# Two gated transformer blocks: the norm's constant added on VectorE, the power on GpSimd, and GpSimd's drains taken out

### What does this kernel compute?

```python
def _layernorm(x, axis=-1, eps=1e-05):
    m = jnp.mean(x, axis=axis, keepdims=True)
    v = jnp.var(x, axis=axis, keepdims=True)
    return (x - m) / jnp.sqrt(v + eps)

# _L0_ffn_ref: 8-bit activations, ternary weights; bitlinear after each norm
h = layernorm(x, ln1_g, ln1_b)
h = bitlinear(h, w1, b1)
h = jax.nn.gelu(h, approximate=False)
h = layernorm(h, ln2_g, ln2_b)          # hidden rows of 1024
h = bitlinear(h, w2, b2)
# _L1_xattn_ref: EPS = 0.001
norm = layer_norm(att + inputs, gamma, beta)
norm2 = layer_norm(att2 + norm, gamma, beta)
norm3 = layer_norm(ff + norm2, gamma, beta)
return jax.nn.relu(norm3)
# the whole
x = x + jnp.tanh(g_xattn[0]) * _L0_xattn_ref(_layernorm(x), ctx_1024, ...)
x = x + jnp.tanh(g_ffn[0]) * _L0_ffn_ref(_layernorm(x), ...)
x = x + jnp.tanh(g_xattn[1]) * _L1_xattn_ref(_layernorm(x), ctx_1024, ...)
x = x + jnp.tanh(g_ffn[1]) * _L1_ffn_ref(_layernorm(x), ...)   # 8 experts, top 2
```

### What was edited?

The multiply-add on the variance moves from GpSimd to VectorE (into `group_moments`, with a drain of its own). For the hidden rows it stays on GpSimd, and the power behind it waits for a semaphore in place of a drain. At the end of the third stage GpSimd's drains also become semaphore counts.

```diff
-            def rsqrt(dst, var, a, c, half, done):
-
-                pool.tensor_scalar(dst, var, a, c, ALU.mult, ALU.add)
-                pool.drain()
-                pool.tensor_tensor(dst, dst, half, ALU.pow).then_inc(done, 1)
+            def rsqrt(dst, var, half, done):
+
+                pool.tensor_tensor(dst, var, half, ALU.pow).then_inc(done, 1)
...
+            roots = itertools.count()
+
             def hidden_rstd(t, rows=1):
                 pool.wait_ge(f_sq, t + rows)
-                rsqrt(rstd2[:, t:t + rows], ysq[:, t:t + rows], 1.0 / H, LN_EPS, minus_half[:, 0:rows], f_rstd)
+
+                pool.tensor_scalar(rstd2[:, t:t + rows], ysq[:, t:t + rows], 1.0 / H, LN_EPS, ALU.mult, ALU.add
+                                   ).then_inc(var_made, 1)
+                pool.wait_ge(var_made, next(roots) + 1)
+                rsqrt(rstd2[:, t:t + rows], rstd2[:, t:t + rows], minus_half[:, 0:rows], f_rstd)
...
             def d_rsqrt(b, g, n):
 
                 pool.wait_ge(d_moments[g], 4 * b + n + 1)
-                rsqrt(rstd[:, GB + g, :], moments[:, GB + g, :, 1], 1.0, L1_EPS if n < 3 else LN_EPS,
-                      minus_half[:], d_rstd[g])
+                rsqrt(rstd[:, GB + g, :], moments[:, GB + g, :, 1], minus_half[:], d_rstd[g])
...
-            stage_end(pool, END_3)
-
-
-            pool.memset(strictly_lower[:], 1.0)
-            pool.memset(ones5[:], 1.0)
+
+            pool.sem_inc(stage_done, 1)
+            wait_alone(pool, stage_done, 5 * END_3)
+
+
+            pool.memset(strictly_lower[:], 1.0).then_inc(r_const, 1)
+            pool.memset(ones5[:], 1.0).then_inc(r_const, 1)
...
-            pool.drain()
-
+                      allow_small_or_imprecise_dtypes=True).then_inc(r_const, 1)
+            pool.wait_ge(r_const, 8)
             pool.affine_select(out=strictly_lower[:], in_=strictly_lower[:], compare_op=ALU.is_gt, fill=0.0,
-                               base=0, pattern=[[1, P]], channel_multiplier=-1)
-            pool.drain().then_inc(r_const, 1)
+                               base=0, pattern=[[1, P]], channel_multiplier=-1).then_inc(r_const, 1)
...
-            def group_moments(tile_of, k, done):
+            def group_moments(tile_of, k, done, a=1.0, c=L1_EPS):
 
                 for j in range(G):
                     dve.bn_stats(stats[:, j, :], tile_of(j))
                 dve.drain()
                 for j in range(G):
                     dve.bn_aggr(moments[:, k, j, :], stats[:, j, :])
+                dve.drain()
+                dve.tensor_scalar(moments[:, k, :, 1], moments[:, k, :, 1], a, c, ALU.mult, ALU.add)
                 dve.drain().then_inc(done, 1)
```

More of the change, by code:

```diff
@@ L14 @@
 from contextlib import ExitStack
+import itertools
 import concourse.bass as bass
@@ L339, in high_set @@
             return next(s for s, held in enumerate(HIGH_SETS) if n in held)
+        var_made = sem("var_made")
         const_made, gates_made = sem("const_made"), sem("gates_made")
@@ L604, in load_low, with a_rsqrt @@
                                    accum_op=ALU.add).then_inc(low_in, 16)
-            def a_rsqrt(g, a, c, n):
+            def a_rsqrt(g, n):
                 pool.wait_ge(a_moments, NG * n + g + 1)
-                rsqrt(rstd[:, g, :], moments[:, g, :, 1], a, c, minus_half[:], a_rstd)
+                rsqrt(rstd[:, g, :], moments[:, g, :, 1], minus_half[:], a_rstd)
             def a_add_b2(g):
@@ L615, in _ @@
             for g in range(NG):
-                a_rsqrt(g, 1.0, LN_EPS, 0)
+                a_rsqrt(g, 0)
             pool.wait_ge(in_b1, 16)
@@ L647, in c_rsqrt @@
                 pool.wait_ge(c_moments, GB * b + g + 1)
-                rsqrt(rstd[:, g, :], moments[:, g, :, 1], 1.0, LN_EPS, minus_half[:], c_rstd)
+                rsqrt(rstd[:, g, :], moments[:, g, :, 1], minus_half[:], c_rstd)
             for g in range(GB):
-                a_rsqrt(g, 1.0 + LN_EPS, LN_EPS ** 2, 1)
+                a_rsqrt(g, 1)
             pool.wait_ge(b1_high, 2)
@@ L731, in _ @@
             load_low(EARLY * EBLK + 6, EARLY * EBLK + LATE)
-            stage_end(pool, END_3)
-            pool.memset(strictly_lower[:], 1.0)
-            pool.memset(ones5[:], 1.0)
+            pool.sem_inc(stage_done, 1)
+            wait_alone(pool, stage_done, 5 * END_3)
+            pool.memset(strictly_lower[:], 1.0).then_inc(r_const, 1)
+            pool.memset(ones5[:], 1.0).then_inc(r_const, 1)
             pool.iota(iota_e[:], pattern=[[1, E]], base=0, channel_multiplier=0,
-                      allow_small_or_imprecise_dtypes=True)
+                      allow_small_or_imprecise_dtypes=True).then_inc(r_const, 1)
             pool.iota(iota_p[:], pattern=[[1, P]], base=0, channel_multiplier=0,
-                      allow_small_or_imprecise_dtypes=True)
+                      allow_small_or_imprecise_dtypes=True).then_inc(r_const, 1)
             pool.iota(iota_j[:], pattern=[[1, TILES]], base=0, channel_multiplier=0,
-                      allow_small_or_imprecise_dtypes=True)
+                      allow_small_or_imprecise_dtypes=True).then_inc(r_const, 1)
             pool.iota(code_in[:], pattern=[[0, NT], [1, K]], base=1, channel_multiplier=K,
-                      allow_small_or_imprecise_dtypes=True)
+                      allow_small_or_imprecise_dtypes=True).then_inc(r_const, 1)
             pool.iota(code_tile[:], pattern=[[K * P, NT], [0, K]], base=0, channel_multiplier=0,
-                      allow_small_or_imprecise_dtypes=True)
+                      allow_small_or_imprecise_dtypes=True).then_inc(r_const, 1)
             pool.iota(pad_row[:], pattern=[[0, 1]], base=B * S, channel_multiplier=1,
-                      allow_small_or_imprecise_dtypes=True)
-            pool.drain()
+                      allow_small_or_imprecise_dtypes=True).then_inc(r_const, 1)
+            pool.wait_ge(r_const, 8)
             pool.affine_select(out=strictly_lower[:], in_=strictly_lower[:], compare_op=ALU.is_gt, fill=0.0,
-                               base=0, pattern=[[1, P]], channel_multiplier=-1)
-            pool.drain().then_inc(r_const, 1)
+                               base=0, pattern=[[1, P]], channel_multiplier=-1).then_inc(r_const, 1)
             load_high(E - 1)
@@ L1185, in a_moments_of @@
                 dve.wait_ge(in_x[g], 16)
-                group_moments(res_tile(g), g, a_moments)
+                group_moments(res_tile(g), g, a_moments, 1.0, LN_EPS)
             def a_normalise(g):
@@ L1213, in a_to_stream @@
                 dve.drain()
-                group_moments(res_tile(g), g, a_moments)
+                group_moments(res_tile(g), g, a_moments, 1.0 + LN_EPS, LN_EPS ** 2)
                 for j in range(G):
@@ L1336, in c_moments_of @@
             def c_moments_of(b, g):
-                group_moments(lambda j: res[:, TB * b + G * g + j, :], g, c_moments)
+                group_moments(lambda j: res[:, TB * b + G * g + j, :], g, c_moments, 1.0, LN_EPS)
             def c_normalise(b, g):
@@ L1461, in d_to_stream @@
                 dve.drain()
-                group_moments(lambda j: res[:, TB * b + G * g + j, :], GB + g, d_moments[g])
+                group_moments(lambda j: res[:, TB * b + G * g + j, :], GB + g, d_moments[g], 1.0, LN_EPS)
             def d_norm4(b, g):
@@ L1578, in _ @@
             dve.reciprocal(denom[:], denom[:])
-            dve.wait_ge(r_const, 1)
+            dve.wait_ge(r_const, 9)
             for k in range(K):
@@ L2173, in _ @@
             stage_end(pe, END_3)
-            pe.wait_ge(r_const, 1)
+            pe.wait_ge(r_const, 9)
             pe.wait_ge(r_count, 1)
```

### Where does the old version spend its time?

The page is one execution under the profiler, slowest core; times in us unless marked ns, Lnnn a source line. Parts: engine busy times, 40 slices in busy tenths (PEclk is TensorE's granted clock), DMA queues, the critical chain, the costliest instruction groups (busy, mean ns, idle before and its releaser), DMA issues.

```text
span 752.2 us, 13689 instructions
## 1 busy us (share of the span) xinstructions
PE 561.5 (75%) x4082; PEld 403.9 (54%) x4136; DVE 452.2 (60%) x1194; ACT 310.8 (41%) x645; POOL 257.9 (34%) x275
## 2 busy tenths in 40 slices
PE   4776574596799595897744614789999999999980
PEld 3765132253566464474632404567777878777760
DVE  3698399645665693177376555845555655555650
ACT  2666386287544232645314221313434443444330
POOL 2253342211201154324341234223444455544431
PEclk9869566599799797999756855569999999999996
DMA  7600700000000088879753456841232222232224
GB/s 265 201 2 3 109 1 0 1 0 1 0 1 1 0 135 124 113 77 109 115 89 52 57 56 106 89 147 31 45 52 43 50 42 44 46 52 42 42 30 126
DMA packets 48020, 47.00 MB, mean 62 GB/s; under 512 B 6022, under 2 KB 42090, under 8 KB 47947
## 3 DMA queue, kind: packets, MB, share of 16 engines
q0 software_dynamic: 33216, 31.36, 31.0%
q1 hardware_dynamic: 14763, 15.12, 6.1%
HBM read 49.66 MB, written 11.47 MB: 81 GB/s over the span
## 4 chain that ended last, share of the span: by engine, by line
PE 44%; issue 19%; DVE 15%; POOL 7%; ACT 6%; DVEq 3%; DMA 3%; POOLq 1%; ACTq 1%; SPq 0%
PE ps L2232 14%; PE ps L2240 7%; PE ps L1766 6%; PE ps L2242 5%; PE ps L2017 3%; POOL rstd L591 2%; DVE EWS L1320 2%; POOL EWS L597 2%; DVE EWS L1322 2%; DVE EWS L1311 1%; POOL EWS L603 1%; PE ps L1953 1%; PE ps L2216 1%; DMA res<-in_x_dram 1%; PE ps L2189 1%
## 5 line engine op out<-in xcount | busy, mean ns | idle before, releaser
L2232 PE MATMUL ps<-xT,EWS 128*128 128x128 bf16 x1872 | 158.2, 221 | 4.5 <-DVE xT L1677 3.2
L2232 PEld LDWEIGHTS ps<-xT,EWS 128*128 x1872 | 131.1, 98 | 42.2 <-issue 6.4
L1147 ACT ACTIVATE hid<-ps,expert_b 128x128 f32<-128x128 f32 x312 | 84.9, 383 | 108.0 <-PE ps L2232 108.0
L770 POOL DMA_INDIRECT sum_rows<-rows_out,dst_now x39 | 66.6, 1709 | 116.1 <-DVE src_now L1687 95.6
L2240 PE MATMUL ps<-EWS,hid 128*128 x263 | 99.3, 380 | 2.0 <-DVE hid L1696 1.6
L2242 PE MATMUL ps<-EWS,hid 128*128 x312 | 85.0, 273 | 4.0 <-issue 1.1
L1677 DVE COPY xT<-ps 128x512 bf16<-128x512 bf16 x39 | 16.5, 424 | 74.9 <-PE ps L2216 74.9
L761 POOL DMA_INDIRECT rows_in<-split_rows,src_now x39 | 41.2, 1056 | 33.9 <-DVE src_now L1687 23.2
L1696 DVE TENSOR_TENSOR hid<-hid 128x1024 bf16<-128x1024 f32 x39 | 48.0, 1230 | 3.9 <-issue 1.4
L2046 PE MATMUL ps<-ident,acc 128*128 128x128 f32 x64 | 12.6, 361 | 47.5 <-DVEq L1437 23.0
L1766 PE MATMUL ps<-VP,EWS 128*128 128x333 f32 x144 | 45.1, 459 | 2.2 <-ACT EWS L998 2.2
(11 more groups left out here) (275 smaller groups left out, 1137.5 us busy)
## 6 DMA issues: line engine op xcount, KB each, us to landing
EWS<-in_L_ffn_W_dram POOLq DMA_DIRECT2D x64, 256.0 KB, 8.1
res<-in_x_dram SPq DMA_DIRECT2D x4, 512.0 KB, 9.0
res<-EWS POOLq DMA_DIRECT2D x4, 512.0 KB, 9.7
acc<-f2b_s POOLq DMA_DIRECT2D x4, 512.0 KB, 7.2
split_rows<-EWS SPq DMA_DIRECT2D x4, 512.0 KB, 5.1
sum_rows<-res SPq DMA_DIRECT2D x4, 512.0 KB, 4.2
EWS<-in_L_ffn_w_dram SPq DMA_DIRECT2D x1, 1024.0 KB, 10.3
stage_in<-in_L_ffn_w_dram SPq DMA_DIRECT2D x1, 1024.0 KB, 12.3
```

Source lines behind the costliest of these rows:

```text
L770: pool.indirect_dma_start(out=sum_rows, out_offset=bass.IndirectOffsetOnAxis(ap=dst_now[:, u:u + 1], axis=0), in_=rows_out[:, u, :], in_of ...
L1147: last = act.activation(hid[:, v, m * P:(m + 1) * P], bank(2 + 2 * v + m // 4)[:, (m % 4) * P:(m % 4 + 1) * P], ACT.Gelu_apprx_tanh, bias= ...
L2232: last = pe.matmul(dst, lhsT, rhs, start=(n == 0), stop=(n == len(terms) - 1))
```

### How long did it take before?

| | us |
|---|---|
| median of 3 runs | 753.68 (752.78 to 755.99) |
| the profiled execution: its time, its span | 753.96, 752.2 |
| busy, share of the span: TensorE | 561.5 (75%) |
| VectorE | 452.2 (60%) |
| ScalarE | 310.8 (41%) |
| GpSimd | 257.9 (34%) |
| GpSimd's multiply-add of four variances per row, L589, 28 times | 7.1 busy, 253 ns each |
| GpSimd's power, L591, 28 times | 28.9 busy, 1033 ns each |
| mean granted clock of TensorE | 0.83 |

### What happened to the run time?

Change in run time: -3.1%.

The changed kernel took 730.66 us (median of 4 runs, 730.10 to 734.19) against 754.84 us of the kernel before in the same series (752.78 to 757.79): ratio 0.9687, 95% interval 0.9640 to 0.9734, about 24 us faster.

A forecast was written before the change was run, and what follows sets the result against it. Up to 460 us a serial chain of norms, attention and quantised layers bounds it; 35.5 us of waits, less 8 and 2, leave 25, less 4 for additions: net 21, 753.7 - 21 = 732.7 us, range 725 to 743.

The forecast's parts named there:

- The power isn't held up by loads in flight; the drain is.: GpSimd's root: as the multiply-add ran at once with eight weight loads in flight, the power behind it should too.
- The opposite case: GpSimd's power itself held until the DMAs land: waits stay, 28 additions add 7 us, 761 us; chance of slower 0.02.
- 35.5 us of waits end: VectorE's 29.3 us of waits for GpSimd's root, between 240 and 460 us, plus 6.2 us of the hidden row.
- 8 us of them are lost: Before the normalisation at 399.7 us: 7.6 us mostly becomes ScalarE's wait for the same loads; 8 us taken off.
- 2 us lost in the turn beside batch 1's attention: 2 us taken off the gain for the first batch's attention tiles, which TensorE bounds.
- 6.2 us for the first hidden row: The drain holding the first hidden row behind four bias DMAs for 6.21 us; its removal counted as 6.2 us gained.
- 4 us for the additions on VectorE: 28 small VectorE operations with drains, 0.25 us each, cost 7 us, of which about 4 us lie on the chain.
- The expert layer isn't touched: The expert stage, 500 us to the end, is TensorE's and the change leaves it alone.

### Why was the prediction right?

The change made the kernel 24 us faster, 754.84 to 730.66 us, because GpSimd's drains had waited for the DMAs that GpSimd itself had issued, weight loads above all, and VectorE had waited for the root behind them. With nothing but those drains put back into the changed kernel it took 759.57 us; with nothing but the drains replaced by semaphores in the kernel before, it took 726.81 us (the kernel before took 757.23 us beside these two). That is the cause from both sides. And in the eleven stalls looked at, the power behind the drain started 0.6 to 1.2 us after the DMA traffic had stopped. The forecast was 732.7 us, 725 to 743.

- **The power isn't held up by loads in flight; the drain is.** This was the step that all the rest stands on, and it was right. With eight loads issued from 369.30 us on, the changed kernel's power starts at 376.44, while ScalarE sees the loads only at 382.87. The opposite case, a power held by the DMAs and 761 us, did not come about. Drains put back at 21 of the 38 powers, where GpSimd had issued no DMA just before, cost nothing: 729.37 us, although one of them still waited 3.4 us for the tail of earlier DMAs.
- **35.5 us of waits end, but in the last turn 8 us of them are lost, since ScalarE must wait for the same loads before its copies.** The mechanism was right. VectorE had waited 20.9 us in the last turn, and the turn became 12.1 us shorter (26.8 us ahead at its end, 14.7 at its start); the drains of that turn put back alone cost 10.5 us by the medians. ScalarE waited for the loads until 382.87 us, negated four blocks to 386.8, and TensorE stood 5.9 us before the feed-forward's first product. So 8.8 us of the waits did not shorten the turn: 2.5 us of them stayed, for a power that stood behind the issue of a bias DMA, and the rest holds ScalarE's wait and the additions, which no run separates.
- **2 us lost in the turn beside batch 1's attention, which TensorE bounds.** Wrong, and in sign. The turn had 8.5 us of waits, of which 6.5 were counted, and it became 12.6 us shorter; its drains put back alone cost 10.5 us by the medians. The step took TensorE's products at fixed durations. With fewer gaps TensorE was granted 0.92 of its full clock there in place of 0.85, and was busy 93.5 us in place of 101.1 with the same products; with that turn's drains back it was 0.86 and 99.9 us. All traces with drains in that turn (three) show the low clock and all without (five) the high one. About 4 us of the turn's gain are not in VectorE's waits; that they are all the clock's was not measured.
- **6.2 us for the first hidden row.** Too large. The wait went, but the multiply-add ahead of it came 1.3 us later, so the power started only 4.8 us earlier. The trace after was 4.9 us ahead at 133 us and 2.1 us at 165 us and 252 us. The drain put back there alone made the power wait 3.5 us and cost 2.9 us by the medians, nothing by the ratios, and 3.2 us by the profiled spans. Part of the 4.9 us went back to TensorE's clock: of four groups of four 512-column products between 140 and 157 us, the third took 1.04 us before and 1.89 us after. That the earlier start caused this is not shown; with the drain put back the third group took 1.89 us too.
- **4 us for the additions on VectorE.** Right in size, as far as the runs can tell: with the multiply-add left on GpSimd behind a semaphore the kernel took 3.9 us less by the medians (6.6 us by the ratios, 0.9600 against 0.9687, whose intervals overlap by their ends; 2.0 us by the profiled spans). That kernel also kept the drains at the end of the third stage, which the prediction did not count and no run tests alone.
- **The expert layer isn't touched.** Nearly. It is the same instructions, and the trace after took 292.0 us from the last gate logits to the end, before 288.8 us. Of the 3.2 us, 1.1 us is a wait of all engines for the end-of-stage signal of SyncE's queue (VectorE starts 1.64 us after the last logits in place of 0.51), and 1.1 us is the first 48 expert products, 5.30 us in place of 4.23; the last 1.0 us isn't explained.

So the total was close in part because errors cancelled: 6 us too little for the turn beside the attention, against 4 us too much for the first row and the 3 us that the expert layer took back. The sum of parts also stays open at one place: the drains of the first row, of the turn beside the attention and of the last turn, put back one group at a time, cost 2.9, 10.5 and 10.5 us by the medians, 23.9 us together, while all drains at once cost 28.9 us.

### What carries over to other kernels?

Between two dependent operations on an engine that also issues DMAs, use a semaphore that the first one raises, not a drain: the drain waits for DMAs that have nothing to do with the data. Look for this as idle time named "issue" ahead of a small operation, a few us behind DMA issues of the same engine, that ends 0.6 to 1.2 us after the DMA traffic stops. Moving the first of the two operations to the busier engine was not needed and cost something, about 4 us by the medians. And a wait removed beside a stretch that TensorE fills can be worth more than its length: here 8.5 us of waits gave 12.6 us, and the granted clock rose with it.

### What did the runs show of the hardware?

- A GpSimd drain with the engine's own DMAs in flight took 2.2 to 13.1 us; without any, 0.2 to 0.5 us. In eleven such stalls, of the kernel before and of three with drains put back, the power started 0.6 to 1.2 us after the core's DMA traffic had stopped, wherever the multiply-add stood: at the first hidden rows the traffic stopped at 87.9, 88.0 and 86.8 us, the powers started at 88.62, 88.71 and 87.44 us, and the drains had begun at about 82.4, 85.3 and 84.0 us. The eight weight loads of the last turn show the same from the reader's side: ScalarE's first read came 0.4 us before the power (398.24 and 398.62 us in the kernel before, 402.17 and 402.56 us with every drain put back).
- In the profile eight loads are recorded as over with their issue: in the kernel before they start at 383.87 and last 5.27 us, to 389.14, and ScalarE reads the data from 398.24 on. The Trainium skill, page "Perfetto Trace Analysis", section "DMA Instruction — SWDGE (GPSIMD)", says that the profiler's end of such a DMA is when the last descriptor has been written, not when the data has moved; the trace agrees, with 9.1 us between the two.

```profile
383.87 5.27 POOL L597 DMA_DIRECT2D EWS<-in_L_ffn_W_dram  x8
```

- A power behind a DMA issue of GpSimd is slower: it is recorded with 1.56 us and 1.41 us at 389.22 and 419.47 us of the changed kernel, just behind such issues, where most take 1.01 to 1.03 us.
- TensorE's clock moved by stretches with no change of its instructions: the same 32 gate-logit products took 3.71 us in five kernels without drains in that turn, 6.83, 6.83 and 6.05 us in three with them. Just before these products TensorE stood idle 2.80 us in the kernel before and 1.80 us with that turn's drains put back, and not at all in the changed kernel.
